# Decoder layer, attention part: probabilities and values one step later, query scale moved, steps reordered

**Profiler page.** One profiled execution on the slowest core, in us unless ns is written; L12 is line 12 of the kernel. 1 busy time (PEld: TensorE's weight loads), 2 busy tenths in 40 slices (PEclk: granted clock), 3 DMA queues, 4 the chain that ended last, 5 costly groups with the idle time before them and its releaser, 6 DMA issues.

```text
span 2800.6 us, 43648 instructions
## 1 busy us (share of the span) xinstructions
PE 2587.6 (92%) x14984; PEld 2174.0 (78%) x14984; DVE 1303.9 (47%) x2531; ACT 1142.3 (41%) x2765; POOL 845.3 (30%) x771
## 2 busy tenths in 40 slices
PE   6889989998986888888699999999999999999998
PEld 5777777777765777777588888888888888888887
DVE  5655666666545999999642211122121221212211
ACT  4666666666654555555342222222222222222222
POOL 3333334334326999999300000000181000000000
PEclk8999999999987999999799999999999999999999
DMA  6465565656543454545442110111221111011100
GB/s 139 80 99 88 92 111 86 109 87 95 92 72 91 124 144 124 144 124 146 132 156 78 60 61 1 60 61 60 71 98 58 60 60 61 14 47 60 61 15 15
DMA packets 129941, 233.66 MB, mean 83 GB/s; under 512 B 12312, under 2 KB 20792, under 8 KB 129824
## 3 DMA queue, kind: packets, MB, share of 16 engines
q1 hardware_dynamic: 125104, 223.12, 33.2%
q0 software_dynamic: 2560, 8.39, 0.9%
q10 hardware_dynamic: 2160, 0.53, 0.1%
HBM read 131.18 MB, written 50.50 MB: 65 GB/s over the span
## 4 chain that ended last, share of the span: by engine, by line
PE 50%; DMA 0%; DVE 0%; ACT 0%; issue 0%; SPq 0%; DVEq 0%; ACTq 0%
PE moe_bank L741 17%; PE moe_bank L742 17%; PE moe_bank L743 17%; DMA w_stage<-in_w 0%; DVE w_lo L1387 0%; ACT L1331 0%; SPq L1254 0%; SPq L1258 0%; DVE x_rows L1418 0%; ACT w_hi L1317 0%; DVE h_lo L1401 0%; SPq L1246 0%; ACT hid L1331 0%; ACT h_hi L1335 0%; DVE tile_sum L1350 0%
## 5 line engine op out<-in xcount | busy, mean ns | idle before, releaser
L1401 DVE TENSOR_TENSOR h_lo<-hid,h_hi 128x512 fp32r<-128x512 f32 x256 | 182.5, 713 | 1077.0 <-ACT h_hi L1335 1077.0
L1331 ACT ACTIVATE hid<-moe_bank,b_cols 128x512 f32<-128x512 f32 x256 | 176.4, 689 | 1023.2 <-PE moe_bank L743 1023.2
L741 PE MATMUL moe_bank<-z_hi,w_hi 128*128 128x512 f32 x1024 | 400.1, 391 | 3.0 <-DVE w_lo L1387 3.0
L742 PE MATMUL moe_bank<-z_lo,w_hi 128*128 128x512 f32 x1024 | 399.8, 390 | 0.0
L741 PE MATMUL moe_bank<-w_hi,h_hi 128*128 128x512 f32 x1024 | 398.7, 389 | 0.8 <-DVE h_lo L1401 0.8
L743 PE MATMUL moe_bank<-z_hi,w_lo 128*128 128x512 f32 x1024 | 399.4, 390 | 0.0
L743 PE MATMUL moe_bank<-w_hi,h_lo 128*128 128x512 f32 x1024 | 398.9, 390 | 0.0
L742 PE MATMUL moe_bank<-w_lo,h_hi 128*128 128x512 f32 x1024 | 398.6, 389 | 0.0
L460 DVE TENSOR_REDUCE row_max<-attn_bank 128x2 f32<-128x512 f32 (+1 forms) x192 | 132.7, 691 | 267.2 <-PE attn_bank L563 145.7
L741 PE MATMUL conv_bank<-kv_hi,taps_hi 128*128 128x320 f32 (+1 forms) x640 | 203.6, 318 | 44.8 <-DVE terms L1011 21.3
L741 PEld LDWEIGHTS moe_bank<-z_hi,w_hi 128*128 128x128 f32 x1024 | 192.9, 188 | 43.0 <-issue 3.1
(11 more groups left out here) (185 smaller groups left out, 5162.4 us busy)
## 6 DMA issues: line engine op xcount, KB each, us to landing
q_stack<-r_hi SPq DMA_DIRECT2D x64, 256.0 KB, 7.0
k_stack<-r_hi SPq DMA_DIRECT2D x64, 256.0 KB, 5.7
z_hi<-zT_d SPq DMA_DIRECT2D x16, 1024.0 KB, 7.6
z_lo<-zT_d SPq DMA_DIRECT2D x16, 1024.0 KB, 9.6
x_rows<-x_d SPq DMA_DIRECT2D x16, 1024.0 KB, 8.5
x_in<-in_x SPq DMA_DIRECT2D x16, 512.0 KB, 4.4
q_stack<-r_lo SPq DMA_DIRECT2D x32, 256.0 KB, 8.0
k_stack<-r_lo SPq DMA_DIRECT2D x32, 256.0 KB, 7.7
```

The lines of the kernel that those rows point to most:

```text
L741: pe.matmul(out, lhs[0], rhs[0], start=first, stop=False)
L742: pe.matmul(out, lhs[0], rhs[1], start=False, stop=False)
L1331: act.activation(hid[:, j % 2, :], h_bank[j % 4][:], ACT.Gelu_apprx_tanh, bias=b1_cols[:, e, j:j + 1]).then_inc(h_bank_free, 1)
L1401: dve.tensor_tensor(h_lo[:, j % 2, :], hid[:, j % 2, :], h_hi[:, j % 2, :].bitcast(F32), ALU.subtract).then_inc(h_low, 1)
```

**Old kernel.**

| what | value |
|---|---|
| time, median of 3 runs (lowest to highest) | 2802.47 us (2796.7 to 2808.47) |
| profiled execution: time / span | 2802.26 us / 2800.6 us |
| TensorE busy | 2587.6 us (92%) |
| VectorE busy | 1303.9 us (47%) |
| ScalarE busy | 1142.3 us (41%) |
| GpSimd busy | 845.3 us (30%) |
| mean granted TensorE clock | 0.972 of full speed |

**Task.**

```python
h = layernorm(x)                                  # 16 x 256 x 512
q, k, v = split(h @ Wqkv.T + bqkv, 3)             # 16 heads of 32
q, k = rope(q), rope(k)
att = einsum('bhqd,bhkd->bhqk', q, k) / sqrt(32)
att = softmax(where(causal, att, -inf))
x = x + (einsum('bhqk,bhkd->bhqd', att, v) @ Wo.T + bo)
x = x + xattn(ctx, ctx, layernorm(x))             # long convolution, not changed
x = x + moe(layernorm(x))                         # 2 of 8 experts, not changed
```

**Change tried.** The turned probabilities lag the scores by two steps instead of one, and the values by three instead of two; the inverse of the row sums and the output rows follow one step later, except that y is normalised ahead of the maximum of its step. The maximum is negated by the reduction itself, and the softmax scale goes into the query bias and the copy of the queries instead of into a VectorE operation and the exponential. The key projection of the first groups moves from step 6 to step 4, the two output projections from steps 4 and 5 to 5 and 6, the rotation of those keys from step 9 to 7, and the residual sums from steps 5 and 6 to 6 and 7. In the convolution a semaphore has a new name; this part is left out below.

```diff
@@ -144,7 +144,7 @@
         k_stack = [sb(f"k_stack{i}", [P, NHEAD, T], F32R) for i in range(2)]
         v_rows = [sb(f"v_rows{i}", [P, NT, NHEAD, HD]) for i in range(2)]
 
-        row_max, neg_max = sb("row_max", [P, 2, 4]), sb("neg_max", [P, 12, 4])
+        neg_max = sb("neg_max", [P, 12, 4])
         row_sum, inv_sum = sb("row_sum", [P, NT, NHEAD]), sb("inv_sum", [P, NT, NHEAD])
         probs = sb("probs", [P, 2, 512])
         probsT = sb("probsT", [P, 2, 512])
@@ -175,7 +175,7 @@
         yt_hi_done, yt_lo_done = sem("yt_hi_done"), sem("yt_lo_done")
         wo_done, res_biased, x_mid_done = sem("wo_done"), sem("res_biased"), sem("x_mid_done")
 
-        scores_done, max_done, neg_done, exp_done = sem("scores_done"), sem("max_done"), sem("neg_done"), sem("exp_done")
+        bias_scaled, scores_done, neg_done, exp_done = sem("bias_scaled"), sem("scores_done"), sem("neg_done"), sem("exp_done")
         pt_done, pt_out, pv_done = sem("pt_done"), sem("pt_out"), sem("pv_done")
         ones_built, inv_done, inv_spread, inv_turned, inv_out, y_normed = sem("ones_built"), sem("inv_done"), sem("inv_spread"), sem("inv_turned"), sem("inv_out"), sem("y_normed")
 
@@ -198,9 +198,9 @@
         taps_lo = r_lo[0:CH].rearrange("p a b -> p (a b)")[:, 0:TAPW]
 
         QK_TILES = ((0, 1), (4, 5), (2, 3), (6, 7))
-        QK_AT = (3, 6, 7, 9)
-        AFTER_QK = (4, 7, 8, 10)
-        ROTATED = (6, 9, 10)
+        QK_AT = (3, 4, 7, 9)
+        AFTER_QK = (4, 5, 8, 10)
+        ROTATED = (6, 7, 10)
 
         def group_at(s, first, b2, b3):
 
@@ -335,7 +335,9 @@
                 dst, src = weight_dst(wT_hi, woT_hi, psum, w)
                 act.activation(dst, src, ACT.Copy).then_inc(w_hi_done, 1)
             act.wait_ge(const_loaded, 16 * CONST_LOADS)
+            act.activation(bias_qk[:, 0:KT], bias_qk[:, 0:KT], ACT.Copy, scale=SCALE).then_inc(bias_scaled, 1)
             act.wait_ge(taps_stored, 32)
+            act.wait_ge(bias_scaled, 1)
 
             def exps(b, u):
                 g, qt, heads, nk = unit(u)
@@ -346,7 +348,7 @@
                 for j, r in enumerate(heads):
                     cols = slice(j * nk, (j + 1) * nk)
                     ins = act.activation(probs[:, u % 2, cols], s_bank[u % 2][:, cols], ACT.Exp,
-                                         bias=neg_max[:, u, j:j + 1], scale=SCALE,
+                                         bias=neg_max[:, u, j:j + 1],
                                          accum_out=row_sum[:, qt, 4 * g + r:4 * g + r + 1])
                 ins.then_inc(exp_done, 1)
 
@@ -394,7 +396,7 @@
                         ge(act, r_lo_done, b1.n * 4 + (i - 1))
                         for m, tile in enumerate(QK_TILES[i]):
                             ins = act.activation(q_rot[:, i % 2, m, :], bank[:, m * T:(m + 1) * T], ACT.Identity,
-                                                 bias=bias_qk[:, tile:tile + 1])
+                                                 bias=bias_qk[:, tile:tile + 1], scale=SCALE if tile < KT else 1.0)
                         ins.then_inc(qk_out, 1)
                     if s in (3, 11) and b1:
                         t = (3, 11).index(s)
@@ -402,14 +404,14 @@
                         if t == 0:
                             ge(act, pv_done, b1.n * 12 - 12)
                         act.activation(v_rows[b1.parity][:, t], bank[:].rearrange("p (h d) -> p h d", d=HD), ACT.Copy).then_inc(v_out, 1)
-                    if s == 0 and b3:
-                        probs_out(b3, 11)
-                    if s >= 1 and b2:
-                        probs_out(b2, s - 1)
-                    now = group_at(s, 4, b2, b3)
+                    if s < 2 and b3:
+                        probs_out(b3, s + 10)
+                    if s >= 2 and b2:
+                        probs_out(b2, s - 2)
+                    now = group_at(s, 5, b2, b3)
                     if now:
                         inv_copy(*now)
-                    now = group_at(s, 6, b2, b3)
+                    now = group_at(s, 7, b2, b3)
                     if now:
                         y_high(*now)
                     if b2:
@@ -457,10 +459,8 @@
                 g, qt, heads, nk = unit(u)
                 nh = len(heads)
                 dve.wait_ge(scores_done, b.n * 12 + (u + 1))
-                dve.tensor_reduce(row_max[:, u % 2, 0:nh], s_bank[u % 2][:].rearrange("p (h k) -> p h k", h=nh),
-                                  AX.X, ALU.max).then_inc(max_done, 1)
-                dve.wait_ge(max_done, b.n * 12 + (u + 1))
-                dve.tensor_scalar(neg_max[:, u, 0:nh], row_max[:, u % 2, 0:nh], -SCALE, None, ALU.mult).then_inc(neg_done, 1)
+                dve.tensor_reduce(neg_max[:, u, 0:nh], s_bank[u % 2][:].rearrange("p (h k) -> p h k", h=nh),
+                                  AX.X, ALU.max, negate=True).then_inc(neg_done, 1)
 
             def invert(b, g):
                 dve.wait_ge(exp_done, b.n * 12 + (3 * g + 3))
@@ -485,16 +485,16 @@
 
             def body(b0, b1, b2, b3):
                 for s in range(12):
+                    now = group_at(s, 6, b2, b3)
+                    if now:
+                        normalise(*now)
                     if b2:
                         maxima(b2, s)
                     now = group_at(s, 3, b2, b3)
                     if now:
                         invert(*now)
-                    now = group_at(s, 5, b2, b3)
-                    if now:
-                        normalise(*now)
                     bank = g_bank[(s - 1) % 3]
-                    now = group_at(s, 6, b2, b3)
+                    now = group_at(s, 7, b2, b3)
                     if now:
                         y_low(*now)
                     if s in ROTATED and b1:
@@ -520,8 +520,8 @@
                         norm_stats(b0)
                     if s == 7 and b0:
                         norm_apply(b0)
-                    if s in (5, 6) and b3:
-                        t = s - 5
+                    if s in (6, 7) and b3:
+                        t = s - 6
                         dve.wait_ge(wo_done, b3.n * 2 + (t + 1))
                         dve.wait_ge(res_biased, b3.n + 1)
                         dve.tensor_tensor(x_res[:, t, :], g_bank[(s - 1) % 3][:], x_res[:, t, :], ALU.add).then_inc(x_mid_done, 1)
@@ -637,17 +637,17 @@
                 if s in QK_AT and b1:
                     i = QK_AT.index(s)
                     pe.wait_ge(xt_lo_done, b1.n * 2 + 2)
-                    if i in (1, 3):
-                        pe.wait_ge(qk_out, b1.n * 4 + (i + 1) // 2)
-                    if i == 2 and b3:
-                        pe.wait_ge(x_mid_done, b3.n * 2 + 1)
+                    if i == 2:
+                        pe.wait_ge(qk_out, b1.n * 4 + 2)
+                    if i == 3 and b3:
+                        pe.wait_ge(x_mid_done, b3.n * 2 + 2)
                     project_qk(b1, i, bank)
-                if s in (4, 5) and b3:
-                    t = s - 4
+                if s in (5, 6) and b3:
+                    t = s - 5
                     if b1:
-                        pe.wait_ge(v_out, b1.n * 2 + 1) if t else pe.wait_ge(xt_lo_done, b1.n * 2 + 2)
+                        pe.wait_ge(qk_out, b1.n * 4 + 1) if t else pe.wait_ge(v_out, b1.n * 2 + 1)
                     else:
-                        pe.wait_ge(v_out, 2 * B)
+                        pe.wait_ge(qk_out, 4 * B)
                         pe.wait_ge(x_mid_done, b3.n * 2)
                     pe.wait_ge(yt_lo_done, b3.n * 4 + 4)
                     project_rows((yT_hi, yT_lo), (woT_hi, woT_lo), slice(t * P, (t + 1) * P), slice(0, C), bank, wo_done)
@@ -656,18 +656,18 @@
                 for s in range(12):
                     if b2:
                         scores(b2, s)
-                    if s == 0 and b3:
-                        turn_probs(b3, 11)
-                    if s >= 1 and b2:
-                        turn_probs(b2, s - 1)
-                    now = group_at(s, 4, b2, b3)
+                    if s < 2 and b3:
+                        turn_probs(b3, s + 10)
+                    if s >= 2 and b2:
+                        turn_probs(b2, s - 2)
+                    now = group_at(s, 5, b2, b3)
                     if now:
                         turn_inv(*now)
                     general(s, b1, b3)
-                    if s <= 1 and b3:
-                        values(b3, s + 10)
-                    if s >= 2 and b2:
-                        values(b2, s - 2)
+                    if s < 3 and b3:
+                        values(b3, s + 9)
+                    if s >= 3 and b2:
+                        values(b2, s - 3)
 
             schedule(pe, body)
 
```

(10 more changed lines are left out.)

**After the run.** Run time stayed within half a per cent, down by 0.45%.

The kernel after takes 2790.12 us (median of 9 runs, 2788.42 to 2791.5) against 2803.33 us before (9 runs, 2796.7 to 2808.47): a ratio of 0.9955, with a 95% interval of 0.9945 to 0.9966. That is 13 us less, where 50 were forecast; the forecast range ended at 2782 us.

A forecast was written before the change was run, and what follows sets the result against it. TensorE was taken to bound the attention, its idle stretches adding straight to the time. Terms summed 34 + 10 + 8 + 10 - 12 = 50 us, so 2752 us; predicted 2750 us, range 2722 to 2782 us.

The forecast's parts named there:

- The key stack's wait is less sure; I count half, 10 us.: TensorE's 21.3 us wait for the key stack's DMA: keys projected two steps earlier, DMA behind the later x_mid store; 10 us won.
- The way to no gain that was named: Each batch: DMA behind the late store lands later; 4 us wait with low clock, some 16 times 3.5 us, ending at 2808 us.
- the 2 us that the sum had for a longer drain: End of the pipeline: a longer drain, counted as a loss of about 2 us.
- I expect all 34.3 us for y to go.: TensorE's waits in the attention for normalised y: normalising ahead of the maximum and moving values' steps removes all 34.3 us.
- 9.9 us for probabilities: TensorE's waits in the attention for probabilities: the extra step between exponentials and turning removes all 9.9 us.
- 8 us hidden in weight loads: Weight loads wait 40.1 us for turned probabilities, much hidden behind running matmuls; an estimated 8 us counted as won.
- 10 us of new waits: Steps 11, 0 and 1: ScalarE, with its copies and exponentials, becomes the limit, an estimated loss of 10 us.
- The clock: Behind the key stack's wait TensorE ran at granted clock 0.55 for 3.8 us; remaining wait costs more than its idle time.
- the 65.5 us of waits that the prediction started from: TensorE's waits in the attention: 34.3 us for y, 21.3 us for the key stack's DMA, 9.9 us for probabilities.

**Why the prediction was wrong.**

The forecast of 2750 us added up waits of TensorE that the change removes. The measured time is 2790 us, and the main cause of the difference is an order of DMA issues: SyncE holds the first stack of rotated queries, and the key stack that step 0 of the next pass through the 12 steps needs with it, behind the second store of x_mid (the attention's result), and the change moves that store behind VectorE's step 7. With that stack alone issued ahead of the stores, the changed kernel took 2721.38 us, 69 us less, and one pass (a full body) 44.84 us instead of 50.06. The same reordering in the kernel before gave 2802.96 us, no change.

- **"The key stack's wait is less sure; I count half, 10 us."** This is the step that failed. The late store was named as the risk, but its effect was priced as a gain of 10 us. The wait, TensorE's in step 0 for the key stack's DMA, rose from 21.3 to 42.8 us, a loss of 21.5 us. The earlier projection of the keys did not help, since queries and keys wait for the same store: in one full body, six transfers follow each other in 14.6 us with the DMA engines full (share 1.01), after 8 us in which they were nearly idle (0.09). The prediction had read that the DMA is issued behind the store; it left out how long that holds data that are ready: the first queries were ready at 520.5 us, the store's data at 528.5 us.
- **The way to no gain that was named, a wait of 4 us with a low clock behind it, 2808 us.** This is what the full bodies do: up to 3.3 us of wait and a granted clock of 0.54 for 3.7 us behind it in one body, and they became 0.87 us slower each, 9.6 us over 11 bodies. The total stayed below that figure because the stretch in which the pipeline fills gained 11.7 us and the one behind the last load of x, in which it drains, 10.9 us. So the 2 us that the sum had for a longer drain did not show either.
- **"I expect all 34.3 us for y to go."** They went: TensorE no longer waits there. But a wait removed upstream is kept only if nothing else holds the end of the body. With y normalised ahead of the maximum and nothing else changed, the kernel before gained 10.7 us, and 26.3 us came back as waits for the key stack and for probabilities. In the changed kernel it is the same: over 11 full bodies 27.9 us of waits for y and for probabilities went, and 29.0 us of waits for the key stack and behind ScalarE came. Adding removed waits as independent terms was the second mistake.
- **9.9 us for probabilities and 8 us hidden in weight loads.** The direction was right: the transposes' wait for probabilities went, and the weight loads' wait for turned probabilities fell from 40.1 to 5.9 us. How much of the latter is time cannot be separated here.
- **10 us of new waits because ScalarE limits steps 11, 0 and 1.** In the changed kernel 7.9 us of waits behind ScalarE stand in step 11, near the forecast in size and place, but by luck: they come from the order of DMAs and not from ScalarE's own work, and with the first stack issued ahead of the stores 0.2 us of them were left. In that run 15.1 us of other new waits stand from 100 to 1000 us, in step 2, for the low part of the turned x, which VectorE makes.
- **The clock.** The sum had nothing for it; it was counted only as a remark. Over 11 full bodies the mean granted clock was 0.97 before, 0.94 after, and 1.00 with the first stack issued ahead of the stores, and TensorE was busy for 498.2, 507.3 and 481.2 us with the same 3918 matmuls. So nearly the whole loss of the full bodies, 9.6 us, is busy time (9.0 us) and not idle time (0.6 us). The changed kernel with its order mended ran 81 us below the kernel before, more than the 65.5 us of waits that the prediction started from; 17.1 us of these are busy time of the full bodies, in which the clock and waits hidden in weight loads are not told apart.

GpSimd's Newton steps (for the next batch's layernorm), which lie between its two rotations, were suspected too, as ScalarE waits up to 2.7 us for the second rotation. With them moved behind the second rotation the kernel took 2781.45 us, 9 us less, and the wait for the key stack stayed at 3.0 us a body: a small cost beside the main one.

**What to carry to other kernels.**

When a change moves the producer of one DMA, walk the issuing engine's program order and ask of each issue behind it when its own data was ready; here a stack that stood ready for 8 us in one full body, with the DMA engines nearly idle (share 0.09), was behind the 69 us. Waits that a change removes add up only as far as the last wait of the loop body allows (34.3 us removed, 10.7 us gained), so look first at the wait that closes the body, here the scores of step 0. Price a wait of TensorE with the granted clock of the stretch behind it.

The Trainium skill, in "DMA: Bandwidth & Descriptors", section "Issuing engines are not separate DMA queues", says that transfers from all issuing engines interleave on the same 16 DMA engines, and that issuing from several saves only the sequencer's time. All of the transfers told of here were issued by SyncE, and the six of them filled the engines (share 1.01), so they do not test how transfers of several issuing engines share them. The time that SyncE lost here was spent waiting, not issuing (7.75 us for two stores), and whether a second issuing engine would save it was not tried.

**What was not expected of the hardware.**

In the changed kernel the loss of clock followed waits of TensorE of only 3.3 us: in one full body, the granted clock was 1.00 from 529.3 to 543.9 us and 0.54, close to the lower of its levels 1.2 and 2.4 GHz, for the 3.7 us of step 0 behind the wait. With the wait gone it was 1.00 over 493 us. The Trainium skill, in "TensorE: Matmul & The Clock Gate", Part 1, says that the clock follows how busy TensorE has been recently; these rows agree. Shorter gaps cost the clock only now and then: in the kernel before, idle stretches of 1.13 and 1.11 us with a short group of matmuls between them were followed by 3.6 us at 0.54, and one body later stretches of 1.13 and 1.09 us left it at 1.00. The length of a body goes with its clock: before and after alike, full bodies at a mean clock of 0.96 or 0.97 last 48.3 to 49.4 us and those at 0.93 last 50.3 to 51.2 us.
